# Windowed attention: probabilities as the stationary operand, with the denominator as a seventeenth column

**Trace summary.** How to read it: one execution, slowest core, us unless ns; L and a number is a source line. 1 busy time by engine, 2 the same in 40 slices (tenths; PEclk the granted TensorE clock), 3 DMA queues, 4 the chain that set the end, 5 groups by cost and what they waited for, 6 DMA issues and landing times.

```text
span 432.4 us, 19057 instructions
## 1 busy us (share of the span) xinstructions
PE 307.4 (71%) x7552; PEld 238.4 (55%) x7552; DVE 319.7 (74%) x895; ACT 219.2 (51%) x889; POOL 162.5 (38%) x292
## 2 busy tenths in 40 slices
PE   2588889988999799999799874260756656400795
PEld 0256657656677467677566662260655545400795
DVE  4576946856877667888467663599888888999586
ACT  3255526525544535565256232267687778777300
POOL 3445525525544542665264113000444444200053
PEclk9999959969999979999699996555666675555888
DMA  6143432442444432454413300680000000000049
GB/s 199 39 128 111 136 104 65 119 123 67 119 113 114 135 120 49 133 137 134 111 34 94 80 33 27 187 226 2 0 0 1 2 1 0 1 0 1 2 131 259
DMA packets 27884, 36.03 MB, mean 83 GB/s; under 512 B 4768, under 2 KB 13216, under 8 KB 27808
## 3 DMA queue, kind: packets, MB, share of 16 engines
q1 hardware_dynamic: 27808, 34.92, 28.6%
HBM read 17.62 MB, written 8.39 MB: 60 GB/s over the span
## 4 chain that ended last, share of the span: by engine, by line
PE 46%; DVE 25%; issue 12%; ACT 11%; SPq 2%; DMA 1%; POOL 1%; DVEq 1%; ACTq 0%; POOLq 0%
PE o_ps L480 13%; DVE m L818 9%; PE s_ps L455 7%; DVE o_ps L812 5%; PE o_ps L472 4%; PE s_ps L591 4%; PE b_ps L534 4%; PE a_ps L545 3%; PE s_ps L448 3%; PE a_ps L501 3%; PE a_ps L493 3%; DVE b_ps L812 2%; PE b_ps L519 2%; DVE o_ps L809 1%; ACT z_all L1030 1%
## 5 line engine op out<-in xcount | busy, mean ns | idle before, releaser
L480 PE MATMUL o_ps<-prob_t,v_bd 128*32 128x16 f32 x4096 | 70.1, 211 | 14.0 <-issue 13.7
L480 PEld LDWEIGHTS o_ps<-prob_t,v_bd 128*32 128x32 f32 x4096 | 69.2, 156 | 15.2 <-issue 15.1
L573 PE MATMUL a_ps<-gbd,xr_all 128*128 128x128 f32 x128 | 27.4, 382 | 43.0 <-ACT xn L1026 18.6
L1070 POOL TENSOR_SCALAR q_bd<-z_all,small_sb,consts_sb 128x512 f32<-128x512 f32 x64 | 48.4, 772 | 18.2 <-ACT z_all L922 18.0
L672 DVE STREAM_TRANSPOSE prob_t<-prob 128x1024 f32<-128x1024 f32 x32 | 39.9, 1245 | 13.0 <-ACT prob L888 13.0
L573 PEld LDWEIGHTS a_ps<-gbd,xr_all 128*128 128x128 f32 x128 | 23.6, 276 | 46.9 <-POOL gbd L1086 41.5
L455 PEld LDWEIGHTS s_ps<-k_bd,q_bd 64*64 64x64 f32 x2048 | 37.6, 148 | 17.4 <-issue 17.1
L649 DVE TENSOR_REDUCE negmax<-s_ps 128x32 f32<-128x1024 f32 x32 | 38.4, 1200 | 9.5 <-PE s_ps L455 8.5
L455 PE MATMUL s_ps<-k_bd,q_bd 64*64 64x64 f32 x2048 | 42.6, 236 | 1.5 <-issue 1.5
L654 DVE TENSOR_TENSOR prob<-s_ps,negmax 128x1024 f32<-128x1024 f32 x32 | 39.2, 1225 | 5.8 <-DVE negmax L649 5.5
L818 DVE TENSOR_TENSOR m<-m,o_ps 128x80 f32<-128x80 f32 x196 | 37.0, 230 | 7.9 <-ACT o_ps L1009 7.4
(11 more groups left out here) (135 smaller groups left out, 718.5 us busy)
## 6 DMA issues: line engine op xcount, KB each, us to landing
v_bd<-v_t SPq DMA_DIRECT2D x64, 68.0 KB, 2.3
x_in<-x SPq DMA_DIRECT2D x16, 256.0 KB, 2.9
ctx_in<-ctx SPq DMA_DIRECT2D x16, 256.0 KB, 3.6
x_res<-x SPq DMA_DIRECT2D x16, 256.0 KB, 4.2
xn_scratch<-xn SPq DMA_DIRECT2D x16, 256.0 KB, 2.4
out<-z_all SPq DMA_DIRECT2D x16, 256.0 KB, 2.4
v_bd<-v_t SPq DMA_DIRECT2D x64, 34.0 KB, 2.3
v_bd<-v_t SPq DMA_DIRECT2D x64, 33.8 KB, 2.3
```

What stands on the lines that cost most here:

```text
L480: mm = pe.matmul(o_ps[n.b][c:c + 32, 0, at:at + TB], v_bd[s.b][:, j, :, :, n.g * GT + e, h * U + u].rearrange("p q d -> p (q d)"), prob_t[ ...
L573: mm = pe.matmul(a_ps[:, c], row(xr_all, s)[:, c], gbd[s.b][:, t].rearrange("p a i -> p (a i)"), start=True, stop=True)
L1070: ins = pool.tensor_scalar(q_bd[s1.b][:, :, k, :], q_sb[s1.b].rearrange("p (a t) -> p a t", t=TB), small_sb[:, C_BQ:C_BQ + 1], side_mask[: ...
```

**Starting point.**

| | before |
|---|---|
| times of 3 runs | 438.49, 445.95, 434.49 us |
| median | 438.49 us |
| profiled execution: its time, its span | 434.23 us, 432.4 us |
| granted TensorE clock, mean of the span | 0.816 |
| PE busy | 307.4 us (71%) |
| PE weight loads (PEld) busy | 238.4 us (55%) |
| VectorE (DVE) busy | 319.7 us (74%) |
| ScalarE (ACT) busy | 219.2 us (51%) |
| GpSimd (POOL) busy | 162.5 us (38%) |

**Computes.**

```python
x = x + tanh(g_xattn) * xattn(layernorm(x), ctx, Wq, bq, Wk, bk, Wv, bv, Wo, bo)
x = x + tanh(g_ffn) * ffn(layernorm(x), ...)

def xattn(x, cond, ...):                 # B, C=64, T=512; H=8 heads, hd=8, W=16
    q, k, v = Wq@x + bq, Wk@cond + bk, Wv@cond + bv
    k_win, v_win = windows of 16 positions around t
    dots = einsum('bhdt,bhdtw->bhtw', q, k_win) * hd**-0.5
    attn = softmax(dots, axis=-1)
    out = einsum('bhtw,bhdtw->bhdt', attn, v_win)
    return Wo@out + bo

def ffn(x, ...):                         # 4 streams of 128 per token
    H_res = sinkhorn_log(logits(x), 50 iterations); H_pre, H_post = softmaxes
    return H_res @ streams + (H_pre . streams) @ W_branch * H_post
```

**Modification.** Before, a matmul of the value product had 32 value columns as its stationary operand (4 combinations x 8 channels) and 16 positions of probabilities moving; a separate set of matmuls with ones as the stationary operand gave the denominators, spread over the channels. Now the probabilities of 32 (half, position) rows are stationary, and 68 columns of values move: 4 combinations of 17, of which the last is ones, so that the denominator comes out beside its 16 outputs. Four such matmuls stand side by side in the array's columns. The output then has positions on the partitions. ScalarE copies it out of PSUM and takes the inverse of the 32 denominators per partition; GpSimd multiplies (128 x 512 per group); VectorE turns the product back by 32 x 32 squares (128 x 512), instead of its multiplication of 128 x 256. The output projection becomes 8 matmuls of 128 columns, for one of 512. The mask, which TensorE added through an identity matmul, is written to the scores' PSUM by ScalarE. The output's PSUM has one buffer instead of two.

The order of each engine's program is changed too: the query projection moves from the end of a pair's program to behind the first value product, the statistics of the second norm from the end of a pair to the beginning of the next, and the statistics of the input are taken one pair earlier.

```diff
 # TensorE, scores: the mask
-                    if n.n >= NG:
-                        pe.wait_ge(sub, n.n - (NG - 1))
-                    for j in range(BANKS):
-                        pe.matmul(m_ps[n.g * BANKS + j], ident_bf[:],
-                                  mask_bf[:].unsqueeze(1).broadcast_to([P, GT * V, KW]), ...)
+                    if n.n < NG:
+                        ...
+                    else:
+                        pe.wait_ge(mk, n.n - (NG - 1))
 # TensorE, values
-                    if n.at(-2).exists():
-                        pe.wait_ge(nrm, n.n - 1)
-                    for j in range(BANKS):
-                        for h in range(V):
-                            for u in range(U):
-                                c = 32 * (h * U + u)
-                                pe.matmul(o_ps[n.b][c:c + 32, 1]...[:, j],
-                                          ones[j], prob_t[n.b][:, j, :, h, u, :], start=True, stop=True)
+                    if n.at(-1).exists():
+                        pe.wait_ge(ld, n.n)
+                        pe.wait_ge(ov, n.n)
                     for e in range(GT):
                         for j in range(BANKS):
                             for h in range(V):
-                                for u in range(U):
-                                    c = 32 * (h * U + u)
-                                    at = (e * BANKS + j) * TB
-                                    mm = pe.matmul(o_ps[n.b][c:c + 32, 0, at:at + TB],
-                                                   v_bd[s.b][:, j, :, :, n.g * GT + e, h * U + u].rearrange("p q d -> p (q d)"),
-                                                   prob_t[n.b][:, j, e, h, u, :], start=True, stop=True)
+                                c, at = 32 * (j * V + h), e % (GT // 2) * QD * HW
+                                mm = pe.matmul(o_ps[c:c + 32, e // (GT // 2), at:at + QD * HW].rearrange("p (a w) -> p a w", w=HW),
+                                               prob_t[n.b][:, j, e, h].rearrange("p u t -> p (u t)"),
+                                               v_bd[s.b][:, j, :, n.g * GT + e, h, :],
+                                               start=True, stop=True)
 # TensorE, output projection
-                        pe.matmul(b_ps[:], w5_sb[:, 3, :], o_c[m1.b][:], start=True, stop=True).then_inc(wo, 1)
+                        for x in range(BANKS):
+                            for u in range(U):
+                                for b in range(2):
+                                    mm = pe.matmul(b_ps[halves[b]]...[:, x],
+                                                   w5_sb[:, 3 + x, u * C:(u + 1) * C],
+                                                   o_c[m1.b]...[:, b, u], start=(u == 0), stop=(u == U - 1), ...)
 # ScalarE
+                def masks(n):
+                    if n.at(NG).exists():
+                        a.copy(s_ps[n.g][:], consts_sb[:, K_MASK:K_MASK + KW].unsqueeze(1)
+                               .broadcast_to([P, BANKS * GT * V, KW])).then_inc(mk, 1)
-                    a.activation(rden[m.b][:], o_ps[m.b][:, 1], ACT.Ln).then_inc(ld, 1)
+                    den = o_ps[:, :, 0:OW].rearrange("p k (a w) -> p k a w", w=HW)[:, :, :, U * HD]
+                    a.activation(rden[m.b][:]..., den, ACT.Ln).then_inc(ld, 1)
+                    a.copy(o_all[m.b][:]..., o_ps[:, :, 0:OW]).then_inc(ov, 1)
                     a.wait_ge(ld, m.n + 1)
                     a.activation(rden[m.b][:], rden[m.b][:], ACT.Exp, scale=-1.0).then_inc(rd, 1)
 # GpSimd
+                def divide(m):
+                    ...
+                    pool.tensor_tensor(o_t[m.step.b][:, m.g]..., o_all[m.b]...[:, :, 0:U * HD],
+                                       rden[m.b]....broadcast_to([P, GT * QD, U * HD]), ALU.mult).then_inc(nrm, 1)
 # VectorE
-                    v.tensor_tensor(o_c[m.step.b][:, m.g * HT:(m.g + 1) * HT], o_ps[m.b][:, 0], rden[m.b][:],
-                                    ALU.mult).then_inc(nrm, 1)
+                    v.transpose(o_c[m.step.b][:, m.g], o_t[m.step.b][:, m.g]).then_inc(oc, 1)
```

More of the change, by code:

```diff
@@ L46 @@
 TP = NBLK * KW
-VU = V * U
+HW = U * HD + 1
+VW = V * HW
 BANKS = 2
@@ L52 @@
 HT = BANKS * GT * TB
+OW = GT // 2 * QD * HW
 GROUPS = PAIRS * NG
@@ L74 @@
 K_SIDE = K_HEAD + V
[L75 to L76 removed]
+NCONST = K_SIDE + 2 * U
 NPICK = NS * P + 2 * (NS - 1)
@@ L157, in build @@
         side_mask = consts_sb[:, K_SIDE:K_SIDE + 2 * U]
-        ones = [consts_sb[:, K_ONES + 32 * j:K_ONES + 32 * j + 32] for j in range(BANKS)]
         ident_bf = sb("ident_bf", [P, P], BF16)
@@ L169, in build @@
         k_bd = [sb(f"k_bd{b}", [P, V, TP]) for b in range(2)]
-        v_t = [sb(f"v_t{b}", [P, HD, NBLK, VU]) for b in range(2)]
-        v_bd = [sb(f"v_bd{b}", [P, BANKS, QD, HD, NBLK, VU]) for b in range(2)]
+        v_t = [sb(f"v_t{b}", [P, NBLK, V, HW]) for b in range(2)]
+        v_bd = [sb(f"v_bd{b}", [P, BANKS, QD, NBLK, V, HW]) for b in range(2)]
         stats1 = sb("stats1", [P, 6])
@@ L177, in build @@
         prob_t = [sb(f"prob_t{b}", [P, BANKS, GT, V, U, TB]) for b in range(2)]
-        rden = [sb(f"rden{b}", [P, HT]) for b in range(2)]
-        o_c = [sb(f"o_c{b}", [P, T]) for b in range(2)]
+        rden = [sb(f"rden{b}", [P, GT, QD]) for b in range(2)]
+        o_all = [sb(f"o_all{b}", [P, GT, QD, HW]) for b in range(2)]
         x2 = [sb(f"x2_{b}", [P, T]) for b in range(2)]
@@ L189, in build @@
         q_sb = [z_all[:, b] for b in range(2)]
+        o_t, o_c = ([z_all[:, c + 2 * b:c + 2 * b + 2] for b in range(2)] for c in (2, 6))
         logit = sb("logit", [P, PAIRS, NLOG])
@@ L205, in build @@
         s_ps = [pb(f"s_ps{k}", [P, BANKS * GT * V, KW]) for k in range(NG)]
-        o_ps = [pb(f"o_ps{b}", [P, 2, HT]) for b in range(2)]
+        o_ps = pb("o_ps", [P, 2, 512])
         a_ps = pb("a_ps", [P, 512])
@@ L210, in build @@
         sums_k, lns_k, recs = ([t[:, c * 64:c * 64 + PAIRS * NS].rearrange("p (a n) -> p a n", n=NS)
-                                for t in (o_ps[0][:].rearrange("p a t -> p (a t)"),
-                                          o_ps[1][:].rearrange("p a t -> p (a t)"), b_ps[:])] for c in range(3))
+                                for t in (o_ps[:, 0], o_ps[:, 1], b_ps[:])] for c in range(3))
         m_ps = [s_ps[k // BANKS][:, (k % BANKS) * GT * V:(k % BANKS + 1) * GT * V].rearrange("p a k -> p (a k)")
                 for k in range(NG * BANKS)]
-        NZERO = 8
+        NZERO = 10
         small_ld, w_ld, const_ld, wf_ld = (sem(s) for s in ("small_ld", "w_ld", "const_ld", "wf_ld"))
@@ L227, in build @@
             sem(s) for s in ("q_mm", "k_mm", "v_mm", "q_ev", "q_rdy", "k_ev", "v_ev", "vt"))
-        sc, mx, sub, ex, tr, pv, ld, rd, nrm = (
-            sem(s) for s in ("sc", "mx", "sub", "ex", "tr", "pv", "ld", "rd", "nrm"))
+        mk, sc, mx, sub, ex, tr, pv, ld, ov, rd, nrm, oc = (
+            sem(s) for s in ("mk", "sc", "mx", "sub", "ex", "tr", "pv", "ld", "ov", "rd", "nrm", "oc"))
         wo, xres, x2_rdy = sem("wo"), sem("xres"), sem("x2_rdy")
@@ L247, in run_pairs @@
         def run_pairs(eng, program, after_first=lambda: None):
-            program(Step(-1, 0))
+            program(Step(-2, 1))
             after_first()
-            program(Step(-1, 1))
+            for c in range(2):
+                program(Step(-1, c))
             for i in (0, 1):
@@ L409, in pair @@
                             sp.dma_start(dst[lo:mid, 1, q], src[mid:hi]).then_inc(vx[s1.b], 16)
-                            sp.dma_start(dst[mid:hi, 1, q, 0:HD * NBLK * VU - VU], src[lo:mid, VU:]).then_inc(vx[s1.b], 16)
+                            sp.dma_start(dst[mid:hi, 1, q, 0:(NBLK - 1) * VW], src[lo:mid, VW:]).then_inc(vx[s1.b], 16)
+                    if m2.exists():
+                        sp.wait_ge(xn2_rdy, m2.p + 1)
+                        settle(sp)
+                        sp.dma_start(pick(xn_pair, m2), xn2[m2.b][:]).then_inc(xn_st[m2.b], 16)
                 run_pairs(sp, pair)
@@ L444, in scores @@
                         pe.wait_ge(k_ev, s.p + 1)
-                    if n.n >= NG:
-                        pe.wait_ge(sub, n.n - (NG - 1))
-                    for j in range(BANKS):
-                        pe.matmul(m_ps[n.g * BANKS + j], ident_bf[:],
-                                  mask_bf[:].unsqueeze(1).broadcast_to([P, GT * V, KW]),
-                                  start=True, stop=False, skip_group_check=True)
+                    if n.n < NG:
+                        for j in range(BANKS):
+                            pe.matmul(m_ps[n.g * BANKS + j], ident_bf[:],
+                                      mask_bf[:].unsqueeze(1).broadcast_to([P, GT * V, KW]),
+                                      start=True, stop=False, skip_group_check=True)
+                    else:
+                        pe.wait_ge(mk, n.n - (NG - 1))
                     for e in range(GT):
@@ L510, in pair @@
                         values(first.at(-1))
```

(161 more changed lines are left out.)

70 lines of the change are left out of this document (19 added, 51 removed).

**After the run.** The kernel now needs 1.8% more time.

| | before | after |
|---|---|---|
| median of 4 runs | 441.91 us | 444.51 us |
| range of the runs | 434.49 to 445.95 us | 444.24 to 444.81 us |
| profiled execution: time, span | 434.23, 432.4 us | 444.81, 443.0 us |
| granted TensorE clock, mean | 0.816 | 0.765 |
| PE busy | 307.4 us | 278.9 us |

The change made the kernel slower: the ratio is 1.0184, interval 1.0104 to 1.0264, so it is slower by 1.0 to 2.6%, and whether by more than 2% stays open. (The ratio is not that of the two medians, since it leaves out the disturbed, longer executions of the kernel before and keeps 434.49 and 438.49 us.) 421 us was forecast.

The account below looks back on a forecast made before the run. Mixing VectorE's 12.8 us a pair with TensorE's 17 at half clock, it took 13.6 us: 1.1 us less a pair, 18 us in sixteen pairs, about 1 given back by the drain, hence 421 us, range 400 to 444.

Parts of the forecast that it names:

- TensorE is nearly full: Attention part before the change: TensorE busy 28.85 of 30 us at full clock, 14.7 us a pair, about 235 us for sixteen.
- 8.5 us a pair at full clock: TensorE in the attention part after the change: about 51 us go, 6 us a pair, leaving some 8.5 us.
- a quarter as many matmuls: New value product: a quarter as many instructions, each with 68 moving columns for 16, taking 14 us over 17 groups.
- VectorE is next: Attention part: VectorE limits the gain, with 11.3 us of work a pair plus an estimated 1.5 us of gaps, 12.8 us.
- The doubt: TensorE, busy two thirds of the time, may get the lower clock more often; at half speed 8.5 us become 17.
- The sum: Attention part: 13.6 us a pair, 1.1 us less, 18 us in sixteen pairs, about 1 given back by the drain.
- a mix of 12.8 and 17: Pair length taken as 13.6 us, between VectorE's 12.8 us and TensorE's 17 us at half speed.
- The way to slower: Clock stays at the lower level through most of the attention part: pairs 16 us, about 460 us; slower given 0.19.
- a longer drain: Copy, multiplication and turn lengthen the drain, giving back about 1 us of the 18 us gained in sixteen pairs.

**Why the prediction was wrong.**

421 us and a gain was forecast; the kernel took 444.51 us, 1.8% slower than before (ratio 1.0104 to 1.0264, so whether by more than 2% is open).

**The main cause.** The change takes work off TensorE, but a pair of batch entries took 15.66 us after it and 15.46 us before. In the changed kernel TensorE waits some 2.5 us in every pair for GpSimd's second norm, whose rows it has to transpose. GpSimd now writes q_bd (the queries, laid out for the scores) ahead of that norm, and TensorE's order puts the projection and the next scores behind the transposes; the list of reordered blocks given with the change names neither this swap on GpSimd nor the transposes' move behind the second value product. By the end of each such wait the granted clock has fallen to 1.2 GHz. It stays there through the row transposes (1.12 us, for 0.66 at the higher level), most or all of the projection (2.9 to 3.6 us, for 1.9) and in some pairs part of the scores, all of which stand in the circle that sets the length of a pair. This is shown from two sides. With two useless matmuls in the wait the clock was 1.00, a pair took 13.60 us and the kernel 417.09 us. With the norm put back ahead of q_bd, nothing else changed, the wait was under 1 us, a pair took 13.03 us and the kernel 410.29 us. Either would have made the change a gain: the kernel before took at least 432.25 us in seven runs beside them. So about 2.1 of the 15.66 us are the price of the lower clock (15.66 less 13.60), and the circle would have held the pair at 13.6 us without it.

**"TensorE is nearly full" before.** The prediction started from 14.7 us a pair, with a TensorE busy all the time but for a dip of the clock. That is true only of some pairs, which took 13.3 to 13.7 us. In four others the value product of the kernel before stood still for 2.0 to 2.9 us, and the clock was at half after that; pairs with such a hole or behind one took 15.6 to 17.3 us. The mean was 15.46 us, so the start that the gain was to come off was itself a mixture.

**TensorE's work after, 8.5 us a pair at full clock.** Too low. In the kernel with the wait filled, at full clock and without the filler, the matmuls add up to 10.5 us (two value products of 1.17, two scores of 1.16, query 1.13, keys and values 1.03, transposes 0.66, projection 1.95, logits 1.07). Three terms are off. The prediction's own terms give 8.7 us, not 8.5. The projection was left at its old cost of about 1.1 us. The new value product was put at 0.82 us a group and took 1.17: the prediction counted on a quarter as many matmuls, and they are half as many (64 a group for 128), and it took 6.0 us of idle time of the old ones for work. The Trainium skill, "TensorEngine Tiling (Array Packing)", section Performance Considerations, says that a matmul of very few moving columns takes as long as one of about 60. The rows agree: 128 records of 16 columns took 2.08 us (16 ns each), 64 of 68 columns 1.17 us (18 ns each). Half as many matmuls, each over four times as wide, were worth 0.9 us a group here, and the denominators 0.6.

**"VectorE is next", at 12.8 us a pair.** Close, but only once the circle is open: 13.03 us with the norm moved back, VectorE busy 26 of 30 us. Its turn of the output took 670 ns, against 660 forecast.

**The clock.** The doubt was the right one, and its mechanism was wrong. It was laid to TensorE being busy for two thirds of the time. At nearly the same busy time (22.4 and 22.7 of 30 us) the clock was 0.83 in the changed kernel and 1.00 with the norm moved back; what fell with it was the 2.5 us wait, to under 1 us. The Trainium skill, "TensorE: Matmul & The Clock Gate", section HAM oscillation, describes a kernel in which each wait between bursts of matmuls cuts the clock again, so that every burst starts slow. The trace agrees, with a wait for GpSimd in the place of a DMA: 0.50 from 137 to 143 us, behind a wait of 2.45 us.

**The step that failed.** The sum treated the moved blocks of the engine programs as neutral and took the busiest engine, with a share of half clock, for the length of a pair. The chain of a pair was not followed through the new order: value product, inverse denominators, division, q_bd, norm, transposes, projection, scores, logits, next value product. At full clock it is 13.6 us, already more than VectorE's 12.8, and with the half clock behind the wait 15.2 to 16.6. That the prediction's pair was also 13.6 us is chance: it was a mix of 12.8 and 17. The way to slower had been put at 16 us a pair and 460 us. The pairs did take nearly that, but the kernel before was at 15.46 us and not at 14.7, so 444 us came of it.

**The start.** 1 us was allowed for a longer drain. In the profiled executions the attention part ended 10.25 us later than before. Of that, 8.0 us were lost ahead of the first pair's residual update, 2.5 us in the fifteen intervals from pair to pair, and behind the last update 0.3 us were won: the drain was not longer. So the lower clock and the circle are why the pairs did not get shorter, and the longer run-up of the new order is most of why the kernel got slower. The run-up was read from the traces (the first queries are copied at 14.84 us instead of 9.86, behind a step of the second pair's input norm, which waits 8.62 us for VectorE); no run tested it.

**What to carry to other kernels.**

When a change shortens one engine's work in a pipeline of fixed programs, follow one item through the new order of every engine until it comes back to where it began: where that circle is longer than the busiest engine's work, it is the new period. Here a wait of 2.5 us cost more than itself, since TensorE's next work stood in that circle and ran at half speed: read transposes or projections at both levels before taking a pair for one at full clock. If such a wait can't be taken out by putting the needed block first, matmuls that do nothing may fill it, as they did here; test which of the two it is by doing both. Look at the first pair by itself, too: a new order can lengthen the run-up.

**What was not expected of the hardware.**

Adding 1.98 us of matmuls a pair made the kernel 27 us faster (444.51 to 417.09), since a wait of 0.5 us left the clock at 1.00 where one of 2.45 us was followed by 0.50. With the output projection cut to one matmul behind such a wait (three quarters of that product left out) the kernel took 431.16 us, a gain of 13 us for an expected 33: the lower level passed on to the next instructions instead of ending with the short one. And TensorE can stand still for 2.0 to 2.9 us in the middle of 128 like matmuls with no wait that the profile shows. In the kernel before, all such halts came at the same count of instructions modulo 256, the four long ones with a late packet of the DMA queue called "instruction", so that TensorE was probably out of instructions; no run tested it. In the changed kernel, with half as many matmuls in the value product, no wait of the value product was longer than 1.3 us from 80 to 205 us.
